# One block over groups of four row blocks for the last part of a relational graph layer

### Which function is being tuned?

```python
z_bar = segment_sum(z[edge_type], dst) / maximum(deg, 1)
pre_self = h @ P1 + h @ P2 + z_bar @ P3              # a node's own term
attn_s = leaky(pre_self) @ y_w                       # its score, 8 heads
m = maximum(attn_s, segment_max(attn_e, dst))
e_e, e_s = exp(attn_e - m[dst]), exp(attn_s - m)
denom = segment_sum(e_e, dst) + e_s
t_s = h @ Wc_h + z_bar @ Wc_z
agg = segment_sum(e_e / denom[dst] * t_e, dst) + e_s / denom * t_s
h_new = leaky(agg + residual_weight * h)
layer = where(deg > 0, h_new, h)
```

### What was edited?

The three blocks become one, `relational_output`. The node's rows are loaded in seven groups of four windows, each group with its own pair of transfers and its own semaphore, and the residual weight is loaded first. VectorE begins with the parts of the result that need no scores: `x` gets `h` where a node has no edge, and `rest` holds `h` times the residual weight where it has one. It then adds, scales and applies the leaky step by group; TensorE turns each finished group and scores the one before it between the windows' products. The shares are multiplied by the 0-or-1 mark of a node with edges, so that the selection after the leaky step falls away. The tail on VectorE has six passes of 128 x 3200 in place of eight, and GpSimd has no part.

```diff
-def self_terms(nc, c, a, rel_count, z_rows, deg, dst_term, terms, resid):
...
+def relational_output(nc, c, a, z_rows, y_w):
+    wide = [P, WINDOWS, D]
+    groups = [(w, min(w + 4, WINDOWS)) for w in range(0, WINDOWS, 4)]
+    counts = c.acc[:, :, D + 2 * H8:REL_WIDTH]
...
+        @block.sync
+        def _(sp):
+            sp.dma_start(resid[:], a["L0_gnn_residual_weight"].partition_broadcast(P)).then_inc(resid_in, 16)
+            for g, (w0, w1) in enumerate(groups):
+                sp.dma_start(terms[:, w0:w1, :], c.rel_src_table[w0 * P:w1 * P, :].rearrange("(w n) d -> n w d", n=P)).then_inc(
+                    terms_in[g], 16)
+                sp.dma_start(dst_term[:, w0:w1, :], c.rel_dst_table[w0 * P:w1 * P, :].rearrange("(w n) d -> n w d", n=P)).then_inc(
+                    terms_in[g], 16)
+            sp.wait_ge(resid_in, 16)
+            for g in range(len(groups)):
+                sp.wait_ge(terms_in[g], 32)
...
+            def turn_self(g):
+                pe.wait_ge(leaky_ready, g + 1)
+                if g:
+                    pe.wait_ge(self_t_ready, g)
+                w0, w1 = groups[g]
+                for w in range(w0, w1):
+                    last = nc.tensor.transpose(in_bank(c.banks[2], w - w0, P), dst_term[:, w, :], c.ident[:])
+                last.then_inc(self_turned, 1)
+            def score(g):
+                pe.wait_ge(self_t_ready, g + 1)
+                for w in range(*groups[g]):
+                    last = nc.tensor.matmul(c.banks[3][:, w * H8:(w + 1) * H8], self_t[:, w * P:(w + 1) * P], y_w[:],
+                                            start=True, stop=True)
+                last.then_inc(scored, 1)
             turn(0)
-            for w in range(WINDOWS):
-                if w + 1 < WINDOWS:
-                    turn(w + 1)
-                pe.wait_ge(copied, w + 1)
-                if w >= 4:
-                    pe.wait_ge(window_taken, w - 3)
-                for b in range(2):
-                    last = nc.tensor.matmul(c.banks[4 + w % 4][:, 0:2 * D], count_t[:, w % 2, b, :], z_rows[:, b, :],
-                                            start=b == 0, stop=b == 1)
-                last.then_inc(window_ready, 1)
+            for g, (w0, w1) in enumerate(groups):
+                for w in range(w0, w1):
+                    if w + 1 < WINDOWS:
+                        turn(w + 1)
+                    pe.wait_ge(copied, w + 1)
+                    if w >= 4:
+                        pe.wait_ge(window_taken, w - 3)
+                    for b in range(2):
+                        last = nc.tensor.matmul(c.banks[4 + w % 4][:, 0:2 * D], count_t[:, w % 2, b, :], z_rows[:, b, :],
+                                                start=b == 0, stop=b == 1)
+                    last.then_inc(window_ready, 1)
+                if g:
+                    turn_self(g - 1)
+                if g >= 2:
+                    score(g - 2)
+            score(len(groups) - 2)
+            turn_self(len(groups) - 1)
+            score(len(groups) - 1)
         @block.scalar
         def _(act):
-            for w in range(WINDOWS):
-                act.wait_ge(turned, w + 1)
-                if w >= 2:
-                    act.wait_ge(window_ready, w - 1)
-                nc.scalar.copy(count_t[:, w % 2].rearrange("p b n -> p (b n)"), turned_bank(w)).then_inc(copied, 1)
-        @block.sync
-        def _(sp):
-            sp.dma_start(terms[:], c.rel_src_table.rearrange("(w n) d -> n w d", n=P)).then_inc(terms_in, 16)
-            sp.dma_start(dst_term[:], c.rel_dst_table.rearrange("(w n) d -> n w d", n=P)).then_inc(terms_in, 16)
-            sp.dma_start(resid[:], a["L0_gnn_residual_weight"].partition_broadcast(P)).then_inc(terms_in, 16)
-            sp.wait_ge(terms_in, 48)
+            def copy_self(g):
+                w0, w1 = groups[g]
+                act.wait_ge(self_turned, g + 1)
+                nc.scalar.copy(self_t[:, w0 * P:w1 * P], c.banks[2][:, 0:(w1 - w0) * P]).then_inc(self_t_ready, 1)
+            for g, (w0, w1) in enumerate(groups):
+                for w in range(w0, w1):
+                    act.wait_ge(turned, w + 1)
+                    if w >= 2:
+                        act.wait_ge(window_ready, w - 1)
+                    nc.scalar.copy(count_t[:, w % 2].rearrange("p b n -> p (b n)"), turned_bank(w)).then_inc(copied, 1)
+                if g:
+                    copy_self(g - 1)
+            copy_self(len(groups) - 1)
+            act.wait_ge(args_ready, 1)
+            nc.scalar.activation(f[:], f[:], ACT.Exp)
+            nc.scalar.activation(g_share[:], g_share[:], ACT.Exp).then_inc(exps_ready, 1)
         @block.vector
         def _(dve):
             chain = Chain(dve, vec_done)
-            chain(nc.vector.tensor_reduce(c.mean[:], rel_count, AX.X, ALU.add))
+            chain(nc.vector.tensor_reduce(c.mean[:], counts, AX.X, ALU.add))
             chain(nc.vector.tensor_single_scalar(deg[:, :, 1], c.mean[:], 0.0, ALU.is_gt))
             chain(nc.vector.tensor_single_scalar(c.mean[:], c.mean[:], 1.0, ALU.max))
             chain(nc.vector.reciprocal(deg[:, :, 0], c.mean[:]))
-            dve.wait_ge(terms_in, 48)
-            chain(nc.vector.tensor_tensor(terms[:, :, 0:D], terms[:, :, 0:D], dst_term[:], ALU.add))
-            for w in range(WINDOWS):
-                dve.wait_ge(window_ready, w + 1)
-                nc.vector.scalar_tensor_tensor(terms[:, w, :], c.banks[4 + w % 4][:, 0:2 * D], deg[:, w, 0:1],
-                                               terms[:, w, :], ALU.mult, ALU.add).then_inc(window_taken, 1)
-            dve.wait_ge(window_taken, WINDOWS)
-            nc.vector.scalar_tensor_tensor(dst_term[:], terms[:, :, 0:D], SLOPE, terms[:, :, 0:D], ALU.mult, ALU.max)
+            linked = deg[:, :, 1:2]
+            chain(nc.vector.tensor_scalar(none[:], linked, -1.0, 1.0, ALU.mult, ALU.add))
+            chain(nc.vector.tensor_tensor(rest[:], c.h[:], none[:].to_broadcast(wide), ALU.mult))
+            chain(nc.vector.tensor_tensor(c.x[:], c.x[:], rest[:], ALU.add))
+            dve.wait_ge(resid_in, 16)
+            chain(nc.vector.scalar_tensor_tensor(rest[:], c.h[:], resid[:], linked.to_broadcast(wide), ALU.mult, ALU.mult))
+            chain(nc.vector.tensor_scalar(m_e[:], linked.to_broadcast([P, WINDOWS, H8]), 1.0, BIG, ALU.subtract, ALU.mult))
+            chain(nc.vector.tensor_tensor(m_e[:], m_e[:], c.acc[:, :, D + H8:D + 2 * H8], ALU.add))
+            for g, (w0, w1) in enumerate(groups):
+                dve.wait_ge(terms_in[g], 32)
+                chain(nc.vector.tensor_tensor(terms[:, w0:w1, 0:D], terms[:, w0:w1, 0:D], dst_term[:, w0:w1, :], ALU.add))
+                for w in range(w0, w1):
+                    dve.wait_ge(window_ready, w + 1)
+                    nc.vector.scalar_tensor_tensor(terms[:, w, :], c.banks[4 + w % 4][:, 0:2 * D], deg[:, w, 0:1],
+                                                   terms[:, w, :], ALU.mult, ALU.add).then_inc(window_taken, 1)
+                dve.wait_ge(window_taken, w1)
+                nc.vector.scalar_tensor_tensor(dst_term[:, w0:w1, :], terms[:, w0:w1, 0:D], SLOPE, terms[:, w0:w1, 0:D],
+                                               ALU.mult, ALU.max).then_inc(leaky_ready, 1)
+            dve.wait_ge(scored, len(groups))
+            chain(nc.vector.tensor_copy(self_e[:], scores))
+            chain(nc.vector.tensor_tensor(top[:], m_e[:], self_e[:], ALU.max))
+            chain(nc.vector.tensor_tensor(f[:], m_e[:], top[:], ALU.subtract))
+            nc.vector.tensor_tensor(g_share[:], self_e[:], top[:], ALU.subtract).then_inc(args_ready, 1)
+            dve.wait_ge(exps_ready, 1)
+            chain(nc.vector.tensor_tensor(top[:], c.acc[:, :, D:D + H8], f[:], ALU.mult))
+            chain(nc.vector.tensor_tensor(top[:], top[:], g_share[:], ALU.add))
+            chain(nc.vector.reciprocal(top[:], top[:]))
+            chain(nc.vector.tensor_tensor(top[:], top[:], linked.to_broadcast([P, WINDOWS, H8]), ALU.mult))
+            chain(nc.vector.tensor_tensor(f[:], f[:], top[:], ALU.mult))
+            chain(nc.vector.tensor_tensor(g_share[:], g_share[:], top[:], ALU.mult))
+            sums, own = c.acc[:, :, 0:D], terms[:, :, D:2 * D]
+            scale_heads(nc, chain, sums, f, H8)
+            scale_heads(nc, chain, own, g_share, H8)
+            chain(nc.vector.tensor_tensor(sums, sums, own, ALU.add))
+            chain(nc.vector.tensor_tensor(sums, sums, rest[:], ALU.add))
+            chain(nc.vector.scalar_tensor_tensor(sums, sums, SLOPE, sums, ALU.mult, ALU.max))
+            chain(nc.vector.tensor_tensor(c.x[:], c.x[:], sums, ALU.add))
...
-            self_terms(nc, c, a, rel_count, z_rows, deg, dst_term, src_terms, resid)
-            transpose_windows(nc, c, dst_term, c.h_t)
...
-                @block.gpsimd
-                def _(pool):
-                    nc.gpsimd.tensor_tensor(c.x[:], c.x[:], c.h[:], ALU.add).then_inc(h_added, 1)
-                @block.tensor
```

(60 more changed lines are left out.)

### What does the profiler show before the change?

How to read it: one execution, slowest core, us unless ns; L and a number is a source line. 1 busy time by engine, 2 the same in 40 slices (tenths; PEclk the granted TensorE clock), 3 DMA queues, 4 the chain that set the end, 5 groups by cost and what they waited for, 6 DMA issues and landing times. The chain is left out here.

```text
span 3247.4 us, 50519 instructions
## 1 busy us (share of the span) xinstructions
PE 2008.8 (62%) x14935; PEld 1583.7 (49%) x14935; DVE 1975.7 (61%) x4753; ACT 655.5 (20%) x1569; POOL 1646.1 (51%) x1702
## 2 busy tenths in 40 slices
PE   3399898998975460837675343372556734665756
PEld 2277677676653350727564333262443323544644
DVE  5445776877777730836677514262578625677877
ACT  0211563636464110000000200000004511111002
POOL 0077555454400047777770177777730077777731
PEclk9699899999987655555555655675678855777878
DMA  1278565665523052646551144463533644655641
GB/s 35 84 216 219 165 179 160 171 176 150 157 73 117 1 151 54 193 104 191 146 154 57 46 104 110 122 167 87 136 110 133 271 131 145 191 176 173 208 156 40
DMA packets 348290, 443.06 MB, mean 136 GB/s; under 512 B 50549, under 2 KB 262628, under 8 KB 344068
## 3 DMA queue, kind: packets, MB, share of 16 engines
q1 hardware_dynamic: 281476, 274.44, 27.5%
q0 software_dynamic: 66560, 165.39, 19.9%
HBM read 330.24 MB, written 109.40 MB: 135 GB/s over the span
## 5 line engine op out<-in xcount | busy, mean ns | idle before, releaser
L763 POOL DMA_INDIRECT rows<-gat_table,idx_src x832 | 816.7, 982 | 466.9 <-issue 246.0
L1240 POOL DMA_INDIRECT rows<-rel_src_table,idx_src x416 | 405.7, 975 | 478.8 <-DMA stash<-rows 214.4
L713 DVE TENSOR_TENSOR acc<-acc,psum 128x136 f32 (+1 forms) x1248 | 370.4, 297 | 169.0 <-DVE acc L713 42.8
L691 PE MATMUL psum<-rows,wide_a 128*128 128x136 f32 x1664 | 363.1, 385 | 50.9 <-issue 26.6
L691 PEld LDWEIGHTS psum<-rows,wide_a 128*128 128x128 f32 x1664 | 315.4, 275 | 62.4 <-issue 35.2
L915 POOL DMA_INDIRECT x_nodes<-typed_table,idx_typed x212 | 204.0, 962 | 215.4 <-DMA h_t_spill<-h_t 151.1
L870 PE MATMUL psum<-dst_parts,onehot_t 128*128 x2496 | 253.8, 178 | 34.6 <-issue 16.4
L586 PE MATMUL psum<-ident,h_nodes 128*104 128x128 f32 (+3 forms) x80 | 20.4, 424 | 404.8 <-DVE h_nodes L844 388.9
L1330 DVE TENSOR_TENSOR acc<-acc,psum 128x344 f32 x416 | 212.0, 510 | 81.2 <-PE psum L1415 57.2
L837 DVE TENSOR_TENSOR h_nodes<-rows,psum 128x128 f32<-128x128 f32 (+4 forms) x16 | 7.8, 520 | 409.7 <-DMA rows<-gat_table,idx_src 409.7
L870 PEld LDWEIGHTS psum<-dst_parts,onehot_t 128*128 128x128 bf16 x2496 | 213.0, 104 | 89.4 <-issue 42.7
(11 more groups left out here) (401 smaller groups left out, 3732.3 us busy)
## 6 DMA issues: line engine op xcount, KB each, us to landing
wide_a<-hot_rows SPq DMA_DIRECT2D x208, 256.0 KB
stash<-rows SPq DMA_DIRECT2D x104, 256.0 KB
loaded<-stash SPq DMA_DIRECT2D x104, 256.0 KB
hot_rows<-wide_a SPq DMA_DIRECT2D x104, 256.0 KB
onehot_t<-hot_t_rows SPq DMA_DIRECT2D x208, 128.0 KB
typed_table<-ring SPq DMA_DIRECT2D x25, 1024.0 KB, 3.9
edge_row<-dst_rows SPq DMA_DIRECT2D x104, 128.0 KB
edge_row<-relation_rows SPq DMA_DIRECT2D x104, 128.0 KB
```

Source lines behind the costliest of these rows:

```text
L691: last = nc.tensor.matmul(f.stages[n % len(f.stages)][:, (u % 2) * f.width:(u % 2 + 1) * f.width], f.onehot[:, q % HOT_RING, u, :], f.valu ...
L713: nc.vector.tensor_tensor(c.acc[:, windows[u], :], c.acc[:, windows[u], :], f.stages[n % len(f.stages)][:, (u % 2) * f.width:(u % 2 + 1) * ...
L763: nc.gpsimd.indirect_dma_start(out=rows[:, q % GAT_RING, u, 0:GAT_ROW], out_offset=None, in_=table[:, :], in_offset=bass.IndirectOffsetOnA ...
L1240: nc.gpsimd.indirect_dma_start(out=f.rows[:, r, u, :], out_offset=None, in_=table[:, :], in_offset=bass.IndirectOffsetOnAxis(ap=c.idx_src[ ...
```

### What were the times without the change?

| | before |
|---|---|
| median of 3 runs | 3249.38 us |
| lowest and highest | 3246.7 and 3252.88 us |
| the profiled execution | 3249.19 us |
| its span in the trace | 3247.4 us |
| mean granted TensorE clock (1 is full) | 0.736 |
| busy, share of the span: PE, DVE, GpSimd, ScalarE | 62%, 61%, 51%, 20% |

### What was predicted before the run?

TensorE was taken to set the pace from the first window to the scores, VectorE's wide passes the tail. Scores copied 7.8 us earlier plus 6.6 us off the tail gave 14.4 us, so 3235 us, 8 in 10 between 3229 and 3242.

### Faster or slower?

Change in run time: -0.45%.

| | before | after |
|---|---|---|
| median of 5 runs each | 3247.94 us | 3233.75 us |
| lowest and highest | 3246.7, 3252.88 us | 3231.59, 3236.97 us |
| span of the profiled execution | 3247.4 us | 3234.0 us |
| ratio after to before | | 0.9955, 95% interval 0.994 to 0.997 |

The kernel is 14.2 us faster by the medians. By the interval it is 9.7 to 19.5 us (0.003 and 0.006 of 3247.94).

The account below looks back on a forecast made before the run.

Parts of the forecast that it names:

- The sum: Over the changed stretch, about 1038 to 1136.4 us: 7.8 us by the score copy plus 6.6 us in the tail, 14.4 us.
- The tail loses two of its eight wide passes, 6.6 us: VectorE behind the scores: two wide passes fewer (7.0 us), one small multiplication more (0.4 us), so 6.6 us saved.
- The first window comes 3.2 us sooner: VectorE's start on the windows: first group near 1056.3 us, first window near 1057.1 instead of 1060.3 us.
- all loads landed at the first group: When VectorE reaches the first group, near 1056.3 us, all loads should have landed.
- Turning (transposing on TensorE) and scoring cost 11.2 us: TensorE between and behind the windows: 11.2 us added, 1 us latency for the last group; scores copied 7.8 us earlier.
- GpSimd's dropped addition saves nothing itself: GpSimd's addition lay beside the scoring, so dropping it saves nothing itself.
- The other side: TensorE's window loop: waits keep the clock at 0.52, 21 windows take 2.13 us each, 22 us more; slower had chance 0.03.
- The three wide passes fit into the wait for the loads: VectorE ahead of the windows: the idle 12.2 us take up three wide passes (10.5 us) and small work.

### Why the prediction came true, and where its sum was off

I predicted 3235 us; the measured median was 3233.75 us. The main cause of the gain is that VectorE's work was cut and reordered around TensorE's windows (a window is the work for one block of 128 nodes). In the trace the changed stage, from VectorE's sum of the edge-type counts to its last pass into `x`, went from 97.91 to 81.55 us, 16.4 us less: 9.6 us by the copy of the scores, and 6.7 us in the wide passes behind it. The largest measured step is the add and the leaky step by groups of four windows, 10.3 us against both as whole passes in the same one block, and 6.3 us against the three old blocks with the new algebra.

That the median lies 1.25 us from the forecast is in part luck. The sum gave 14.4 us and the stage itself gave 16.4; the medians, which carry the scatter of the rest of the execution, gave 14.2. Over the seven kernels measured, the saving by the stage and the saving by the median differ by up to 2.7 us, either way.

- **The tail loses two of its eight wide passes, 6.6 us.** Right, and isolated: with the new algebra and the passes ahead put into the old three blocks, the stage took 91.11 us, 6.8 us less than before, and the copy of the scores did not move (64.29 against 64.37 us).
- **The first window comes 3.2 us sooner, since VectorE's add of all terms becomes an add for one group.** Right: 18.55 instead of 21.87 us. With the add and the leaky step whole again and the turning behind all windows, the first window was back at 22.05 us, and the stage took 95.06 us, against 84.76 us with both steps by group and the turning likewise behind. The own loads of each group, which came with the change, are not needed for this: with two whole loads the first window came at 19.12 us. I had all loads landed at the first group, 17.9 us into the stage; they took to 18.4 or 18.5 us, and the first group did not have to wait for the others.
- **Turning (transposing on TensorE) and scoring cost 11.2 us between and behind the windows, plus 1 us of latency, so the scores are copied 7.8 us sooner.** This is the term that was mis-sized. From the start of the first window to the copy of the scores the changed kernel takes 36.2 us; from the start of the first to that of the last window, where my sum began, the kernel before took 25.6 us. The two works thus added 10.6 us, not 12.2, and the scores came 9.6 us sooner. I took their durations from rows at a mean granted clock of 0.81; between the windows they ran at 1.00, where TensorE's rows give 1.4 us for a group of four windows. By that, an estimate, the work for 25 windows is 8.8 us instead of 11.2, and some 1.8 us are latency instead of 1. Moved behind all windows, turning and scoring cost 3.2 us more, at a mean clock of 0.61.
- **GpSimd's dropped addition saves nothing itself.** Right to within 0.1 us: with the new algebra alone, without that addition, the scores were copied at 64.29 instead of 64.37 us. Beside the addition, VectorE's addition of 128 x 200 elements took 6.76 us instead of 0.37, but it ended only 0.2 us behind TensorE's scoring.
- **The other side: the clock stays near half speed because of the pieces, 3257 us.** It did not happen. The loop starts at 0.54, about as before (0.52), and is at 1.00 from 1067 to 1097 us.
- **The three wide passes fit into the wait for the loads.** They do, but I did not see that another part of the change takes the same wait away. With a pair of loads for each group, the passes put back behind the scores made the stage 79.68 us, 1.9 us shorter than with the change; with two whole loads and the passes ahead it was 81.80 us; with neither it was 92.98 us. So own loads and passes ahead are two ways to deal with one wait, each worth 11 to 13 us when the other is missing. "Overlap DMA with compute" is a rule of the Trainium skill (DMA: Bandwidth & Descriptors, Rules for kernel authors): issue the load early, compute, wait late. The traces agree, with 81.80 instead of 92.98 us where the three passes run inside the wait for whole loads, and show that it pays once for one wait.

The 16.4 us split, with each step a measured kernel, in this order: new algebra in the old blocks, -6.8 us; one block with whole steps and the turning behind the windows, +4.0; add and leaky step by group, -10.3; turning and scoring between the windows, -3.2. The split depends on the order, since part of the last three steps is the clock that TensorE happened to be granted: in the +4.0 us it fell from 0.81 to 0.50 in the turning and scoring, which hides what joining the blocks is worth, and some 2.0 of the 10.3 us are the clock as well.

The stage's 16.4 us and the medians' 14.2 us do not contradict each other: the interval of the ratio allows 9.7 to 19.5 us, and the stage began 3.9 us later in the profiled execution after the change than in the one before.

What stays open is why the clock falls to half speed during the turning and scoring in one kernel and not in another; only when it fell was read, from single traces. The order is not all of it: with the three passes put back behind the scores, turning and scoring lie between the windows as in the change, and the last 4 us up to the scores still had a mean clock of 0.73, against 1.00 with the change.

### What carries over to other kernels?

Before you fill a wait for loads with other work, ask whether splitting the load removes the wait: here either gave 11 to 13 us, and in the stage both together were 1.9 us worse than the split alone. Where one engine paces a loop, try to cut the whole-width passes of the engine beside it into the loop's groups; here the scores came sooner only with that, and one block with whole passes copied them 3.9 us later than three blocks did (68.23 against 64.29 us), at a lower clock. A duration read at one granted clock does not carry over to another place: the turning and scoring, read at 0.81, took less between the windows at 1.00 and more behind them at 0.61 and 0.50.

### What did the runs show of the hardware?

- **The granted clock fell while TensorE's rows were full.** With turning and scoring behind the windows, TensorE is busy 12.62 of 13 us and the mean clock is 0.61; with VectorE's steps whole as well, and 4.18 us of idle time ahead of the turning, it is 0.50 over 17 us with TensorE busy for 15.69. One group of four windows took 1.39 us at full clock (2.4 GHz) and 2.45 us at half (1.2 GHz). The Trainium skill (TensorE: Matmul & The Clock Gate, What's actually happening) says that "the default state is throttled, and activity releases the throttle"; TensorE's idle 10.66 us ahead of the changed kernel's window loop and the clock of 0.54 right behind them agree with that. The fall in the first of these two kernels is another thing: the longest idle time between its windows and the fall is 0.77 us.
- **Fourteen loads landed as early as two.** VectorE's wait for all of them ended 18.5 us into the stage with seven pairs (1054.41 less 1035.88, with VectorE's steps whole) and 18.4 us with two whole loads (1056.19 less 1037.79). The Trainium skill's rule to batch transfers to 1 MiB or more (DMA: Bandwidth & Descriptors, Bandwidth) would speak against pairs of 512 and 256 KB; issued one behind the other, they lost 0.1 us here, and the first pair could be used 7.2 us into the stage.
- **VectorE stood still beside GpSimd.** In the kernel before:

```profile
1095.62 6.94 POOL L1621 TENSOR_TENSOR x_nodes<-x_nodes,h_nodes 128x3200 f32<-128x3200 f32 x1 [202.25 <-SPq L1614]
...
1096.02 6.76 DVE L1642 TENSOR_TENSOR small<-small,acc 128x200 f32<-128x200 f32 x1
```

VectorE's addition of 128 x 200 began 0.4 us behind GpSimd's and ended 0.2 us behind it, after 6.76 us; without GpSimd's it took 0.37 us. The Trainium skill (SBUF — State Buffer, SBUF: two separate sides) says that the two share a pair of ports and that whichever starts first holds it for its whole instruction; the two rows agree. Here it cost some 0.1 us: TensorE's scoring ended 0.2 us before VectorE's addition, and without GpSimd's the scores were copied at 64.29 us of the stage instead of 64.37.
